# Moving the load of the self-attention weights from the end of expert 5 to the end of expert 0 in the first mixture of experts

## The edit

The call that loads the self attention's ten arrays moves from the end of expert 5 to the end of expert 0, ahead of the load of expert 3's weights. What is loaded, where to, and what waits for it stay as they are.

```diff
@@ store_results, on SyncE, after the stores of expert e
                             sp.dma_start(by_slot[0][bass.ds(n * P, P)], y[:, bass.ds((n & 1) * D, D)]).then_inc(scattered, 16)
+                        if e == 0:
+                            prefetch(sp)
                         if e + WSLOTS < E:
 
                             load_expert(e + WSLOTS)
-                        elif e + WSLOTS == E:
-
-                            prefetch(sp)
 
                     expert_tiles(sp, store_results)
```

## What the kernel has to compute

```python
x = x + _L0_ffn_ref(_layernorm(x, axis=-1), L0_ffn_router_w, L0_ffn_gate_proj, L0_ffn_up_proj, L0_ffn_down_proj)
x = x + _L1_attn_ref(_layernorm(x, axis=-1), L1_attn_w_qkv, L1_attn_b_qkv, L1_attn_w_dense, L1_attn_b_dense)

# _L0_ffn_ref
routing_weights, routing_idx = jax.lax.top_k(jax.nn.softmax(scores, axis=-1), K)
...
gate = jnp.einsum('bted,edf->btef', dispatched, gate_proj)
up = jnp.einsum('bted,edf->btef', dispatched, up_proj)
act = jax.nn.silu(gate) * up
expert_out = jnp.einsum('btef,efd->bted', act, down_proj)
return jnp.einsum('bted,bte->btd', expert_out, combine_weights)
```

## Where the time went without the edit

| what | value |
|---|---|
| time, median of 3 runs (lowest to highest) | 1990.58 us (1990.0 to 1991.93) |
| time of the profiled execution, its span | 1990.58 us, 1988.8 us |
| TensorE busy over the span | 1766.3 us (89%) |
| VectorE, ScalarE, GpSimd busy | 976.6 us, 649.2 us, 456.9 us |
| the expert tiles of the first mixture on TensorE | from 784 to 1003 us of the span |
| queue of SyncE's loads and stores (q1) | 102720 packets, 167.38 MB, 32.9% of 16 engines |

### One profiled run, no edit

The page is one execution under the profiler, slowest core; times in us unless marked ns, Lnnn a source line. Parts: engine busy times, 40 slices in busy tenths (PEclk is TensorE's granted clock), DMA queues, the critical chain, the costliest instruction groups (busy, mean ns, idle before and its releaser), DMA issues. The chain is left out here.

```text
span 1988.8 us, 38234 instructions
## 1 busy us (share of the span) xinstructions
PE 1766.3 (89%) x13196; PEld 1098.7 (55%) x13196; DVE 976.6 (49%) x1885; ACT 649.2 (33%) x1181; POOL 456.9 (23%) x566
## 2 busy tenths in 40 slices
PE   6993967999999935999979999969979999999987
PEld 5882431222222214888857776744444458888876
DVE  4566987888888654222235555536644211111111
ACT  3561431777777722322211111102221012222211
POOL 1001214244443422410022122100011113232332
PEclk9996995999999966999989999989989999999999
DMA  3014899578888447643421111014160036485652
GB/s 130 11 42 137 284 290 174 99 125 131 128 132 152 56 104 246 220 136 107 149 65 48 32 47 42 16 61 147 64 221 28 26 118 186 106 240 149 166 123 38
DMA packets 141281, 237.39 MB, mean 119 GB/s; under 512 B 24640, under 2 KB 70648, under 8 KB 140464
## 3 DMA queue, kind: packets, MB, share of 16 engines
q1 hardware_dynamic: 102720, 167.38, 32.9%
q0 software_dynamic: 18784, 43.40, 9.7%
q10 hardware_dynamic: 19696, 25.60, 3.6%
HBM read 166.04 MB, written 69.63 MB: 118 GB/s over the span
## 5 line engine op out<-in xcount | busy, mean ns | idle before, releaser
L2089 PEld LDWEIGHTS moe_gu_ps<-moe_xsT,moe_wgu 128*128 128x128 f32 (+1 forms) x3104 | 359.8, 188 | 44.1 <-issue 42.8
L2089 PE MATMUL moe_gu_ps<-moe_xsT,moe_wgu 128*128 128x128 f32 (+1 forms) x3104 | 362.9, 277 | 4.8 <-issue 4.1
L1070 DVE TENSOR_REDUCE xatt_neg_max<-xatt_s_ps 128x1 f32<-128x512 f32 x512 | 318.3, 683 | 50.1 <-PE xatt_s_ps L996 49.8
L1146 ACT ACTIVATE xatt_probs<-xatt_s_ps 128x1024 f32<-128x1024 f32 x256 | 250.9, 1020 | 93.8 <-PE xatt_s_ps L1013 93.8
L2337 DVE TENSOR_TENSOR moe_act_t<-moe_gate,moe_gu_ps 128x128 f32<-128x128 f32 (+1 forms) x194 | 55.3, 286 | 276.7 <-ACT moe_gate L2164 275.8
L2097 PE MATMUL moe_y_ps<-moe_wd,moe_act_t 128*128 128x512 f32 (+1 forms) x388 | 181.3, 598 | 6.2 <-DVE moe_act_t L2337 6.2
L2164 ACT ACTIVATE moe_gate<-moe_gu_ps 128x128 f32<-128x128 f32 (+1 forms) x194 | 53.6, 276 | 389.4 <-PE moe_gu_ps L2089 389.3
L2388 POOL DMA_INDIRECT moe_ring<-moe_xn,moe_slot_token x92 | 88.8, 965 | 178.3 <-ACT moe_xs L2153 50.7
L996 PE MATMUL xatt_s_ps<-xatt_k,xatt_q 102*128 102x512 bf16 x320 | 109.8, 384 | 1.5 <-DVE xatt_neg_max L1070 0.5
L2097 PEld LDWEIGHTS moe_y_ps<-moe_wd,moe_act_t 128*128 128x128 f32 (+1 forms) x388 | 68.4, 192 | 63.5 <-issue 38.7
L996 PE MATMUL xatt_s_ps<-stacks_k,stacks_q 102*128 102x512 bf16 x192 | 76.3, 440 | 26.5 <-DMA xatt_ident<-in_ident 24.1
(11 more groups left out here) (270 smaller groups left out, 2606.1 us busy)
## 6 DMA issues: line engine op xcount, KB each, us to landing
moe_wd<-in_moe_w_down SPq DMA_DIRECT2D x24, 512.0 KB, 7.3
moe_wgu<-in_moe_w_gate SPq DMA_DIRECT2D x16, 704.0 KB, 4.8
moe_wgu<-in_moe_w_up SPq DMA_DIRECT2D x16, 704.0 KB, 6.6
y_rows<-moe_y SPq DMA_DIRECT2D x37, 256.0 KB, 2.2
v_aug<-xproj_v_out SPq DMA_DIRECT2D x8, 1024.0 KB
moe_xn<-moe_ring ACTq DMA_DIRECT2D x8, 1024.0 KB
k_parts<-xproj_part ACTq DMA_DIRECT2D x16, 384.0 KB, 6.5
q_parts<-xproj_part ACTq DMA_DIRECT2D x16, 384.0 KB, 3.7
```

What stands on the lines that cost most here:

```text
L1070: nc.vector.tensor_reduce(neg_max[g % 2][:, j:j + 1], s1_ps[:, bank], AX.X, ALU.max, negate=True).then_inc(max_done, 1)
L1146: nc.scalar.activation(probs[:, u % 4], s2_ps[:, u % 2], ACT.Exp).then_inc(exp_done, 1)
L2089: mm = nc.tensor.matmul(gu_ps[0:size, m, g * P:(g + 1) * P], wgu[s][:, g, c, at:at + size], xsT[:, c], start=(c == 0), stop=(c == DC - 1))
```

## On the chip

The edit cost 0.68% of the run time.

| | before | changed |
|---|---|---|
| time, median of 6 runs each | 1990.29 us | 2004.51 us |
| lowest to highest | 1988.41 to 1993.86 us | 2003.43 to 2011.14 us |
| span of the profiled execution | 1988.8 us | 2003.1 us |
| first and last query product of the self attention, start | 1018.7, 1300.1 us | 1033.3, 1314.7 us |

The changed kernel takes 1.0068 times as long (95% interval 1.0054 to 1.0083). That is about 13.5 us more, with 11 to 16.5 us inside the interval; the two medians lie 14.2 us apart. Ten further executions of the changed kernel took 1999.54 to 2008.45 us, median 2003.5. The last row of the table places the loss: behind the mixture everything runs 14.6 us later and stays so. Some 1.3 us of that shift was there before the change acts (the first load of the burst starts at 819.34 instead of 818.03 us), so about 13.3 us arise between 819 and 1033 us.

What follows compares the result with a forecast made beforehand. TensorE was taken to bound the expert tiles; the queue would drain at about 818 + 15.6 + 4 + 4 = 842 us instead of 834, costing TensorE 8 us once over 1990.5 us: 1998.5 us, range 1993 to 2006.

Steps and rivals of the forecast that it cites:

- the old place cost nothing: Expert tiles at 952 us: TensorE busy 5.00 of 5.00 us, so removing the loads gives nothing back by itself.
- hold SyncE beyond that slack: SyncE's queue after expert 0: drains at about 842 us instead of 834; at the old place under 1 us was left.
- the two ways: First, expert 3's loads hang at issue, second copy 9 us late; second, only the store hangs, third copy 6 us late.
- due at 832 us, would be 9 us late: Down product needing the second copy: due at 832 us, copy at about 841 if expert 3's loads hang at issue.
- The sum of 8 us: TensorE's expert tiles: the time TensorE loses, once, from late copies of 9 or 6 us.
- The range: Whole kernel: 1993 to 2006 us around 1998.5 us; chances faster 0.04, same 0.18, slower 0.78.
- the gathers beside the burst would add 4 us: SyncE's queue from 818 us: some 4 us for the gathers before it drains at about 842 us.
- expert 3's loads another 4 us: Behind the burst on the same queue: 1.5 MB, 4 us at 392 GB/s, before SyncE's turn for expert 1's first tile.
- the 15.6 us of the old place: Old place, from 952.37 us: the next store's issue hangs until 967.94 us, 15.6 us after the first load.
- the time would stay if the queue took expert 3's loads behind the burst at once: SyncE's queue: stores land between larger transfers, copies keep their slack, time 1990.5 us; chance of same 0.18.

## Looking back

### Why the prediction was right, and where its size fell short

The main cause: SyncE issues loads and runs the handshake of the result buffer in one program, and the burst moved to a place where its issues last too long. Ten loads of the next part and three of expert 3 held SyncE from 819.34 to 841.59 us. The counter that frees half of `y` came only then, VectorE's copy waited 15.30 us for it, and TensorE waited 10.71 us and then ran at half clock for a while, 2.65 us more. That is 13.4 us. The measured ratio of 1.0068 (interval 1.0054 to 1.0083) makes it 13.5 us; the medians, 2004.51 and 1990.29 us, lie 14.2 us apart. The proof is the changed kernel with the number of parts of `y` raised from two to four and nothing else altered: with SyncE held just as long and the same transfers under way, the kernel took 1.0008 times the time before (0.9995 to 1.0020), and TensorE waited for no data. The times of such variants below are against 1992.16 us for the kernel before.

Step by step:

- That the old place cost nothing and so nothing was to be gained: right. TensorE had no wait but 1.6 us of issue from 820 to 1003 us before the change. There the burst ran 8.3 us and only the store behind it hung, for 5.49 us; VectorE's copy was 3.81 us late and TensorE's slack just covered it.
- That the same burst with expert 3's loads behind it would hold SyncE beyond that slack: right. Of the two ways in which the prediction saw this, the first came true: the loads themselves hung at issue (7.37 us on the first), and the second copy was the late one. It was put at about 841 us and came at 843.23.
- That the down product, due at 832 us, would be 9 us late in this way: nearly. TensorE was ready at 833.46 us, 1.3 us of the shift because the whole trace runs later, and the copy started 9.8 us behind that. The 9 us counted only to the start of the copy; the product starts 0.94 us after it, and so TensorE waited 10.71 us.
- The sum of 8 us is the term that was mis-sized. It took the middle between the two ways, 9 and 6 us, and it left out the clock. After 10.7 us without work TensorE was granted 0.50 of its clock (1.2 GHz), and the first tile behind the wait took 8.38 us instead of 5.73. The 2.7 us by which the wait was longer than 8 us and the 2.65 us of the clock are the 5.4 us between the forecast and the 13.4 us found. The range held the time, near its upper end.
- That the gathers beside the burst would add 4 us and expert 3's loads another 4 us to the 15.6 us of the old place, 23.6 us in all: the sum was right and its parts only roughly. `y_free` came so late that the copy started 23.9 us after the first issue. With the burst placed after expert 3, where GpSimd gathers nothing, this fell to 18.2 us, and the kernel took 1998.24 us. By that, in single executions, the gathers and whatever else differed were worth 5.7 us and the loads behind the burst 2.6 us. That the two errors nearly cancel is luck.
- What the prediction did not see: 256 KB of the burst, the mask array, go in pieces of 128 B. Their cost was inside the 15.6 us taken from the old place, so the sum held it unnamed. With this array alone left at the old place SyncE came back 4.2 us earlier, and the kernel took 1999.37 us.
- That the time would stay if the queue took expert 3's loads behind the burst at once: it did not take them at once. Having them accepted at once by another order does not save the time either: issued ahead of the burst they took 1.7 us, the burst behind them held SyncE instead, and the kernel took 2000.73 us, 1.0050 times the time before.

The Trainium skill, in "Perfetto Trace Analysis", section "DMA Instruction — HWDGE (DVE, Sync)", says that the bar of such an instruction ends when the issuing sequencer is free again, that the data movement is not in it, and that a DMA engine may start on the descriptors before all are generated, particularly when they are more than the descriptor buffer holds. The trace agrees as far as it can show: the same load of 512 KB is 0.40 us long where SyncE's queue has nothing but a store before it and 7.37 us behind the burst, and the next instruction of SyncE starts only when it has ended. Whether a buffer was full no run here shows.

### What to carry to other kernels

Before a burst of loads is moved to an earlier place on an engine, ask what else that engine's program does there: behind a burst a single load can hold the issuing engine (here 7.37 us), and every handshake that follows in its program comes later by as much. Compare the time from the first issue to the engine's next handshake (here 18 to 24 us) with the time until somebody needs it (here 14 us), and look for a bar that is already long in the old place: the 5.49 us store and the copy that was 3.81 us late showed how little was left. More parts of the buffer that the handshake frees can take such a delay out, if there is room: four instead of two did (1.0008 times the time before). Three would not have been enough by an estimate from that run: the third copy, made at 836.07 us, would have waited for the turn and started at 843.59, and the down product behind it, which started at 839.69 us, would have been 4.8 us later. To issue the burst from another engine, which has no such handshake, was not tried.

### What the runs showed of the hardware

- The issue of a load, and not only its landing, can be slow behind other loads. In the changed kernel the first loads of 1024 KB took 0.40, 0.68, 1.36 and 3.75 us to issue, and the 512 KB load behind all ten took 7.37 us. At the old place, with fewer other transfers, the fourth took 1.04 us.
- Small pieces cost more than their bytes. The windows of the changed kernel show 396 GB/s at a DMA share of 1.05 from 827 to 832 us and 216 GB/s at 0.95 from 837 to 842 us; from 836 to 842 us 2298 of 2930 packets were under 512 B. Leaving 256 KB of 128 B pieces out of the burst freed 4.2 us of SyncE's time in the profiled execution. The Trainium skill, "DMA: Bandwidth & Descriptors", section "Specifications", puts the smallest transfer at full rate at 512 B; the trace agrees with that direction.
- A wait of 10.7 us on TensorE cost 2.65 us more through the clock (0.50 granted from 837 to 847 us, 0.76 in the 5 us behind). Waits of 5.0, 5.8 and 6.6 us in other variants cost 2.6, 1.9 and 2.9 us, so in these four executions the clock's part did not grow with the length of the wait.
